# Scan stage of a macaron block on one core: the convolution mix and the step size move to TensorE, and the small VectorE steps are handed out in pairs

### What does this kernel compute?

```python
x1 = silu(causal_conv(xz_x, conv_w1, dilation=1) + conv_b1)
x2 = silu(causal_conv(xz_x, conv_w2, dilation=2) + conv_b2)
gate = softmax(conv_gates)
xc = gate[0] * x1 + gate[1] * x2                     # 256 channels x 512 steps
dt_low, B, C = split(xc.T @ W_x.T)                   # 64, 16 and 16 columns
delta = softplus(dt_low @ W_dt.T + b_dt)
for t:                                               # for each of 16 states n
    h = h * exp(delta_t * A) + delta_t * B_t * xc_t
    y_t = sum over n of h * C_t
y = (y + D_param * xc) * silu(z)
x = x + y @ W_out.T
# then x + 0.5 * MoE(layernorm(x)), whose routing is worked out in the same stage
```

### What does the change do?

- The mix `gate[0]*x1 + gate[1]*x2` is made by TensorE with two diagonal matrices (`mixer`), 4 products into psA and psR, and ScalarE copies it to `xc`; VectorE's `scalar_tensor_tensor` and ScalarE's scaling ahead of it go.
- delta is added up by TensorE from three terms through the identity, 6 products into psA and psR, and ScalarE copies it; two VectorE operations of 128x1024 go, one (`correct`) stays.
- ScalarE's silu reads z from PSUM, without a copy ahead of it.
- The chained small steps of norm and router on VectorE are no longer run to their end in one place: each chain is begun at its n, and before each state's first product every chain that is open takes two steps.
- Several steps stand at other n (silu 8 to 6, mix 10 to 8, projection 10 to 9, softplus 12 to 11, the router's last part a sequence later), and the loop over sequences is written out, where 10 of 16 had run in a hardware loop.
- In the prologue the convolutions of the first sequence go to banks of their own.

```diff
+class Between:
+    def begin(self, part):
+        if next(part, self) is not self:
+            self.parts.append(part)
+    def step(self):
+        for part in list(self.parts):
+            if next(part, self) is self:
+                self.parts.remove(part)
...
+                for c in range(2):
+                    nc.vector.tensor_scalar(k.mixer[:, c, :], k.ident[:, :], k.gates[:, c:c + 1], None, ALU.mult)
...
+            def mix(s):
+                pe.wait_ge(silu_done, s + 1)
+                pe.wait_ge(z_done, s * DT + DT)
+                for dt, out in enumerate((psA, psR)):
...
+                    nc.tensor.matmul(out[:, :], mixer[:, 0, :], pre[:, dt, :], start=True, stop=False)
+                    nc.tensor.matmul(out[:, :], mixer[:, 1, :], pre[:, DT + dt, :], start=False, stop=True).then_inc(mixes, 1)
...
+            def sizes(s):
+                pe.wait_ge(turned, min(s + 2, BATCH))
+                pe.wait_ge(v_ready, s + 1)
+                for dt, out in enumerate((psA, psR)):
...
+                    nc.tensor.matmul(out[:, :], k.ident[:, :], v[:, dt, :], start=True, stop=False)
...
+                    nc.tensor.matmul(out[:, :], k.ident[:, :], rest[:, dt, :], start=False, stop=False)
...
+                    nc.tensor.matmul(out[:, :], k.ident[:, :], absv[:, dt, :], start=False, stop=True).then_inc(sized, 1)
...
+                    if n in (5, 6) and after:
+                        conv_z(s + 1, n - 5, psA[:, :])
+                    if n == 8 and after:
+                        mix(s + 1)
+                    if n == 9 and after:
+                        project(s + 1, 1 - b)
...
+                    if n == 14 and after:
+                        sizes(s + 1)
...
+            def to_delta(s, b):
+                for dt, front in enumerate((psA, psR)):
+                    act.wait_ge(sized, s * DT + dt + 1)
+                    nc.scalar.activation(delta[:, b, dt, :], front[:, :], ACT.Copy).then_inc(delta_ready, 1)
...
-            def mix(s, b):
-                dve.wait_ge(halved, s + 1)
-                nc.vector.scalar_tensor_tensor(out=xc[:, b, :, :], in0=pre[:, 2:4, :], scalar=gates[:, 1:2], in1=xc[:, b, :, :],
-                                               op0=ALU.mult, op1=ALU.add).then_inc(mixed, 1)
...
-            def step_sizes_2(s, b):
-                dve.wait_ge(l_ready, s + 1)
-                chain(nc.vector.tensor_tensor(rest[:, :, :], absv, rest[:, :, :], ALU.subtract))
-                nc.vector.tensor_tensor(delta[:, b, :, :], rest[:, :, :], v[:, :, :], ALU.add).then_inc(delta_ready, 1)
...
+            def weigh(s, b):
+                dve.wait_ge(delta_ready, s * DT + DT)
+                at_least(dve, dBx_done, s * NB)
                 nc.vector.tensor_tensor(ux[:, :, :], delta[:, b, :, :], xc[:, b, :, :], ALU.mult).then_inc(ux_ready, 1)
...
+            def state(s, n):
...
+                small.step()
+                small.step()
+                at_least(dve, h_half, m)
                 nc.vector.tensor_tensor(psX[:, 0, :], ux[:, 0, :], BC[:, c % SLOTS, 0, n % CHUNK, :], ALU.mult).then_inc(dBx_half, 1)
...
+                    if n == 13 and after:
+                        correct(s + 1)
+                    if n == 13 and before:
+                        small.begin(R.dve_2b(nc, dve, chain, s - 1, 1 - b))
+                    if n == 15 and after:
+                        weigh(s + 1, 1 - b)
```

More of the change, by code:

```diff
@@ L99, in weave, with __init__, finish @@
                 parts.remove(part)
+class Between:
+    def __init__(self):
+        self.parts = []
+    def begin(self, part):
[5 more added lines that the diff above has]
+                self.parts.remove(part)
+    def finish(self):
+        while self.parts:
+            self.step()
 class Core:
@@ L1214, in scan_stage @@
-        dA_ready, dBx_done, h_ready, hc_ready, y_summed, y_ready, out_summed, added, cleared, z_done, h_half, dBx_half, v_half = map(
-            sem, "dA_ready dBx_done h_ready hc_ready y_summed y_ready out_summed added cleared z_done h_half dBx_half v_half".split())
-        block = st.block()
[L1218 to L1239, removed]
+        linked, setup, normed, flipped, turned, fronted, emptied, z_fronted, z_done, silu_done, mixes, mixed = map(
+            sem, "linked setup normed flipped turned fronted emptied z_fronted z_done silu_done mixes mixed".split())
@@ L1241, in _, with at_least @@
+        block = st.block()
+        LAST = BATCH - 1
+        there = lambda s: 0 <= s < BATCH
+        fronts = [psX[:, 0, :], psX[:, 1, :], ux[:, 0, :], ux[:, 1, :]], [psY[:, 0, :], psY[:, 1, :]]
+        def at_least(eng, signal, count):
+            if count > 0:
+                eng.wait_ge(signal, count)
         @block.sync
@@ L1264, in _, with gather @@
         def _(pe):
+            def gather(s):
+                at_least(pe, delta_ready, (s - 1) * DT)
+                if s == 1:
+                    pe.wait_ge(G.taken, 1)
+                G.pe(nc, pe, s, s % 2, s // 2, psR)
             def flip(s):
                 pe.wait_ge(normed, s + 1)
-                if positive(s):
-                    pe.wait_ge(v_ready, s)
+                at_least(pe, v_ready, s)
                 for j in range(ST):
@@ L1271, in flip, with conv @@
                 last.then_inc(flipped, 1)
[L1273 to L1285, removed]
-                last.then_inc(fronted, 1)
+            def conv(s, g, out):
+                c, dt = g // DT, g % DT
+                pe.wait_ge(turned, s + 1)
+                if s > 0:
+                    at_least(pe, delta_ready if g == 0 else emptied, s * DT if g == 0 else s * 4 + g)
+                for t in range(TAPS):
+                    back = (TAPS - 1 - t) * (c + 1)
+                    last = nc.tensor.matmul(out, Wtap[:, c, t, dt * P:(dt + 1) * P], hT[:, PAD - back:PAD - back + SEQ], start=(t == 0), stop=(t == TAPS - 1))
+                last.then_inc(fronted, 1)
@@ new lines, in conv_z @@
+            def conv_z(s, dt, out):
+                if s > 0:
+                    pe.wait_ge(emptied if dt == 0 else z_done, s * 4 + 4 if dt == 0 else s * DT + 1)
+                nc.tensor.matmul(out, Win[:, INNER + dt * P:INNER + (dt + 1) * P], hT[:, PAD:PAD + SEQ], start=True, stop=True).then_inc(z_fronted, 1)
+            def mix(s):
+                pe.wait_ge(silu_done, s + 1)
+                pe.wait_ge(z_done, s * DT + DT)
+                for dt, out in enumerate((psA, psR)):
+                    if dt == 1:
+                        pe.wait_ge(G.taken, min(s + 2, BATCH))
+                        at_least(pe, added, s - 1)
+                        at_least(pe, R.rowed, s - 2)
+                    nc.tensor.matmul(out[:, :], mixer[:, 0, :], pre[:, dt, :], start=True, stop=False)
+                    nc.tensor.matmul(out[:, :], mixer[:, 1, :], pre[:, DT + dt, :], start=False, stop=True).then_inc(mixes, 1)
@@ L1300, in steps @@
                 nc.tensor.matmul(psA[:, :], Wdt[:, dt * P:(dt + 1) * P], low[0:RANK, :], start=True, stop=True).then_inc(dt_summed, 1)
+            def sizes(s):
+                pe.wait_ge(turned, min(s + 2, BATCH))
+                pe.wait_ge(v_ready, s + 1)
+                for dt, out in enumerate((psA, psR)):
+                    if dt == 1:
+                        at_least(pe, R.centred, s - 1)
+                    nc.tensor.matmul(out[:, :], k.ident[:, :], v[:, dt, :], start=True, stop=False)
+                    if dt == 0:
+                        pe.wait_ge(rest_ready, s + 1)
+                    nc.tensor.matmul(out[:, :], k.ident[:, :], rest[:, dt, :], start=False, stop=False)
+                    if dt == 0:
+                        pe.wait_ge(l_ready, s + 1)
+                    nc.tensor.matmul(out[:, :], k.ident[:, :], absv[:, dt, :], start=False, stop=True).then_inc(sized, 1)
             def out(s):
                 pe.wait_ge(y_ready, s + 1)
-                if there(s, 3):
-                    pe.wait_ge(G.taken, s + 4)
+                pe.wait_ge(G.taken, min(s + 4, BATCH))
                 for j in range(ST):
@@ L1314, in total @@
                 pe.wait_ge(hc_ready, s * NB + n + 1)
-                if n == 0 and positive(s):
-                    pe.wait_ge(y_ready, s)
+                if n == 0:
+                    at_least(pe, y_ready, s)
                 if n == SKIP:
@@ L1322, in total, with logits, places @@
                 last.then_inc(y_summed, 1)
[L1324 to L1359, removed]
+            def logits(s):
+                pe.wait_ge(added, s + 1)
+                pe.wait_ge(mixed, min(s + 3, BATCH) * DT)
+                at_least(pe, R.rowed, s)
+                R.pe_1a(nc, pe, s, s % 2)
+            def places(s):
+                pe.wait_ge(added, min(s + 2, LAST))
+                R.pe_2(nc, pe, s, s % 2)
             pe.wait_ge(setup, 1)
-            G.pe(nc, pe, 0, 0, 0, psR)
+            gather(0)
             flip(0)
-            for g in range(6):
-                conv(0, g)
+            gather(1)
```

(210 more changed lines are left out.)

110 lines of the change are left out of this document (38 added, 72 removed).

### What does the profiler show before the change?

One profiled execution on the slowest core, in us unless ns is written; L12 is line 12 of the kernel. 1 busy time (PEld: TensorE's weight loads), 2 busy tenths in 40 slices (PEclk: granted clock), 3 DMA queues, 4 the chain that ended last, 5 costly groups with the idle time before them and its releaser, 6 DMA issues. The chain is left out here.

```text
span 3374.5 us, 51040 instructions
## 1 busy us (share of the span) xinstructions
PE 2491.8 (74%) x12640; PEld 1765.4 (52%) x12640; DVE 2166.0 (64%) x6388; ACT 1584.9 (47%) x3126; POOL 1667.9 (49%) x1350
## 2 busy tenths in 40 slices
PE   3229996777399954289976878887888788749992
PEld 3229994555399933279952333333333333229992
DVE  4234446766444444334526999999999999964543
ACT  3115554444255532145535655556666555614551
POOL 4645551333355435645523556566655566645541
PEclk9999998777599966589988998989899898979996
DMA  9137771111277722167733333333334333327775
GB/s 305 45 105 221 220 213 58 42 48 32 83 221 218 220 92 78 58 202 218 219 104 108 132 126 127 127 127 127 132 123 137 117 126 121 135 75 219 221 216 177
DMA packets 268801, 478.95 MB, mean 142 GB/s; under 512 B 37453, under 2 KB 181803, under 8 KB 268560
## 3 DMA queue, kind: packets, MB, share of 16 engines
q1 hardware_dynamic: 225280, 405.41, 39.9%
q0 software_dynamic: 34816, 68.00, 5.6%
q10 hardware_dynamic: 8592, 4.33, 0.4%
HBM read 383.22 MB, written 98.54 MB: 143 GB/s over the span
## 5 line engine op out<-in xcount | busy, mean ns | idle before, releaser
L1496 POOL TENSOR_TENSOR ssm_HC<-ssm_H,ssm_BC 128x1024 f32<-128x1024 f32 x256 | 602.4, 2353 | 518.3 <-DVE ssm_psX L1558 478.6
L1321 PE MATMUL ssm_psY<-ssm_HC,ident 128*128 128x512 f32 x1024 | 542.4, 659 | 165.5 <-POOL ssm_HC L1496 163.8
L1321 PEld LDWEIGHTS ssm_psY<-ssm_HC,ident 128*128 128x128 f32 x1024 | 197.7, 205 | 438.5 <-POOL ssm_HC L1496 221.4
L1429 ACT ACTIVATE ssm_dA<-ssm_delta,A 128x511 f32<-128x511 f32 x512 | 332.2, 708 | 107.2 <-DVE ssm_delta L1533 91.2
L1566 DVE TENSOR_TENSOR_SCAN ssm_H<-ssm_dA,ssm_psX 128x512 f32<-128x512 f32 x256 | 309.5, 1209 | 4.4 <-issue 2.6
L1568 DVE TENSOR_TENSOR_SCAN ssm_H<-ssm_dA,ssm_psX 128x512 f32<-128x512 f32 x256 | 305.6, 1194 | 0.0
L397 POOL DMA_INDIRECT xslots<-att_r_xn,att_r_idx x128 | 126.5, 989 | 256.7 <-DVE att_r_idx L377 220.3
L1283 PE MATMUL ssm_psA<-ssm_hT,Wtap 128*128 128x512 f32 x512 | 232.7, 597 | 3.3 <-ACT ssm_pre L1390 2.3
L801 POOL DMA_INDIRECT b_back<-b_yr,b_to_row x144 | 139.8, 971 | 159.3 <-DVE b_yr L876 120.9
L801 POOL DMA_INDIRECT a_back<-a_yr,a_to_row x144 | 139.8, 971 | 158.6 <-DVE a_yr L876 126.1
L801 POOL DMA_INDIRECT d_back<-d_yr,d_to_row x144 | 139.8, 971 | 156.5 <-DVE d_yr L876 121.3
(11 more groups left out here) (516 smaller groups left out, 5903.5 us busy)
## 6 DMA issues: line engine op xcount, KB each, us to landing
ssm_BC<-bc_rows SPq DMA_DIRECT2D x128, 1024.0 KB
a_W<-in_l_pack SPq DMA_DIRECT2D x72, 514.0 KB
b_W<-in_l_pack SPq DMA_DIRECT2D x72, 514.0 KB
c_W<-in_l_pack SPq DMA_DIRECT2D x72, 514.0 KB
d_W<-in_l_pack SPq DMA_DIRECT2D x72, 514.0 KB
a_xs<-xslots SPq DMA_DIRECT2D x72, 131.0 KB
b_xs<-xslots SPq DMA_DIRECT2D x72, 131.0 KB
c_xs<-xslots SPq DMA_DIRECT2D x72, 131.0 KB
```

The costliest lines, as they stand in the source:

```text
L1321: last = nc.tensor.matmul(psY[:, dt, :], k.ident[:, :], HC[:, n % RP, dt, :], start=(n == 0), stop=(n == NB - 1))
L1429: last = nc.scalar.activation(dA[:, n % RA, dt, 1:], delta[:, b, dt, 1:], ACT.Exp, scale=A[:, dt, n:n + 1])
L1496: nc.gpsimd.tensor_tensor(HC[:, n % RP, :, :], H[:, n % RH, :, :], BC[:, n // CHUNK % SLOTS, 1, n % CHUNK:n % CHUNK + 1, :].to_broadcast([ ...
```

### What were the times without the change?

| | us |
|---|---|
| median of 3 runs | 3380.24 (3380.09 to 3381.04) |
| profiled execution | 3376.57 |
| span of that execution | 3374.5 |
| PE busy in the span | 2491.8 (74%) |
| DVE (VectorE) busy | 2166.0 (64%) |
| ACT (ScalarE) busy | 1584.9 (47%) |
| POOL (GpSimd) busy | 1667.9 (49%) |

### What did the forecast say?

The prediction took VectorE to set the scan stage's pace, busy 72.27 of 74.2 us a sequence. From 3380 us it took 88 us of gain and added 15 us of waits, giving 3307 us, between 3280 and 3345.

### Did it help?

Run time went up by 1.4%.

The changed kernel took 3422.6 us (median of 6 runs, 3420.46 to 3429.3) against 3379.67 us for the kernel before in the same comparison. The medians are 43 us apart; the ratio over all fast runs is 1.0136, with a 95% interval of 1.0123 to 1.0149, or 46 us slower. The profiled execution has a span of 3413.6 us (before: 3374.5).

A forecast was written before the change was run, and what follows sets the result against it.

The forecast's parts named there:

- 88 us less work on VectorE: Scan stage, VectorE: gross gain of some 88 us from three operations taken off and waits hidden by stepping in pairs.
- the three operations taken off: VectorE, mix and step size: three 128x1024 operations leave, 3.7 us a sequence, about 56 us over 15 sequences.
- the pairs: VectorE's chained small steps: stepping in pairs hides about half of 33 waits, 2 us a sequence, 32 us in all.
- the scans' waiting at 1 us a sequence, 15 us: VectorE's scans wait for ScalarE's next dA, as silu and softplus stand nearer to them: 1 us a sequence, 15 us.
- The way to the other side that I named: Nearly full TensorE answers ScalarE late; VectorE stands still 7 us a sequence; about 3395 us; chance of slower 0.09.
- 9 forecast: TensorE: ten more 512-column products a sequence add about 9 us to 61.56 us, fitting about 68.5 us only just.
- The small terms: Loop over sequences written out: worth a few microseconds, which a longer tail takes back.

### Why was the prediction wrong?

The forecast was 3307 us: 88 us less work on VectorE, 15 us of new waits. The kernel took 3422.6 us, 43 us slower than before.

- **The work taken off was right.** From the first u (delta times xc) to the router's last step the scan stage took 1216.3 us before (1802.4 to 3018.7 us) and 1258.6 us after (1802.5 to 3061.1). VectorE's idle times in it, those over 0.15 us added up from its timeline, are 31.9 and 163.1 us, which leaves 1184.4 and 1095.5 us: 89 us less, where 88 were forecast. By the same sum every reordered kernel leaves 1093 to 1099 us. Of the 89 us, 55.6 are the busy time of the three operations taken off (56 forecast); the other 33 are what remains for the pairs (32 forecast) and everything else, which no run took apart.
- **The failed step is the term "the scans' waiting at 1 us a sequence, 15 us".** Measured, VectorE waits 131 us more than before, and 131 less 89 is the 42 us by which the stage grew. It does not wait at the scans (1.7 us in all) but at four small steps: 91.2 us in front of the router's maximum, 35.9 in front of the norm's Newton step, 12.8 in front of the router's positions, 8.0 in front of the step that reads the router's exponential. I asked when dA and delta come, and not when each small step's input comes; an engine that works in order loses as much at a step of 0.19 us as at a scan.
- **The main cause of the slower time is the order on ScalarE.** The change put the router's norm and copy from states 6 and 8 to states 9 and 10, between the projection's copy and softplus, and softplus there starts 7.6 us behind that copy. TensorE stands in order at the second step-size product until softplus frees its bank, the sums and the scores queue behind it, and VectorE, in order too, stands at the maximum. Taking the router's norm (eight operations, 3.2 us) out of that stretch brought the kernel from a ratio of 1.0136 to 1.0015, 41 us of 46. Adding 1.64 us a sequence of work that nothing reads inside the stretch brought it to 1.0270, 45 us more; the same work two states earlier, where ScalarE was waiting anyway, left it at 1.0130. One remedy stands untested: the change put scores and maximum both at state 12, where the maximum had stood a state behind the scores, and no run asks for the maximum a state later. How much of the 91.2 us is asking too early, and not answering late, is open.
- **Two ways that look as good did not help.** With the scores put ahead of the second product the kernel took 3441 us, since the wait moved to the router's exponential (71.8 us) behind the same softplus. With the whole chain from mix to softplus one state earlier it took 3420 us: the trace shows TensorE at the held product earlier too, standing 4.43 us instead of 1.93.
- **The rest of the loss is of the same kind.** With the router's norm moved, the scores put ahead, the norms' logarithms ahead of the last convolution copy and the router's last chain one state later, the kernel took 3360.0 us, 0.6% faster than before, though 103 us of waits were left, 72 of them for the router's exponential. That these 72 us can go too was not tried.
- **The way to the other side that I named had lateness at softplus right, and the engines the wrong way round.** It had TensorE, nearly full, answer ScalarE late, and dA and delta come late to VectorE, at 3395 us and a chance of 0.09. In the trace ScalarE came late and TensorE waited for it, and VectorE stood at steps of the router and the norm; that 3395 is nearer to 3422.6 than the forecast is luck in part. TensorE wasn't too full: its busy time grew by 7.1 us a sequence (9 forecast) to 68.64 of 79.29, and with the same work it let 62 us go when two other waits were taken away.
- **The small terms.** VectorE's idle time for issuing in front of first products and scans fell from 10.5 to 1.6 us with the loop written out, as forecast; the prologue, which the forecast left out, gave nothing (u of the first sequence starts at 1802.4 and 1802.5 us).

The Trainium skill, "PSUM — Partial Sum Buffer", section "Engine vs sequencer instructions", says that the queues of ScalarE, VectorE and GpSimd are strict FIFO and that matmuls start and complete in program order. The traces agree: the router's maximum of 0.19 us held all scans behind it for 7.72 us. The Trainium skill, "Perfetto Trace Analysis", section "Identifying the Most-Contended Engine", says to optimize the engine of the highest occupancy first. Here that engine was VectorE (72.27 us busy of 74.20 a sequence), and a change that took 89 us of work off it made the kernel 43 us slower; what decided is what the page's next section, "Optimization Strategy", asks: what ends each gap on that engine.

### What carries over to other kernels?

Before work is taken off an engine that works in order, list for each of its instructions, the smallest too, when the input comes on the producing engine's own queue, and what stands ahead of it there; a busy share says nothing about that. When a short step waits, follow its releaser back until an engine is found that is busy with something that nobody is waiting for at that time: in this kernel that was the work to move, and moving the producer of the awaited value, or its whole chain, gained little or lost. Put side work where the engine was waiting anyway, not between a result and the step on it that frees another engine.

### What did the runs show of the hardware?

In this kernel two holds of TensorE cost more than they lasted. In the changed kernel it stood 1.93 us, and the sum behind it took 3.26 us, at a granted clock of 0.60, where 1.88 us at 1.00 is usual; with 1.64 us more in front of softplus it stood 3.47 us, its granted clock fell from 1.00 to 0.50 (1.2 of 2.4 GHz) for the 8.7 us of work behind the hold, and a sequence lost 3.2 us. The Trainium skill, "TensorE: Matmul & The Clock Gate", section "What's actually happening", describes these two levels, the lower one as that of an idle engine; the trace agrees.
